# Attention with its weighings and output projections issued in halves

### What does this kernel compute?

```python
def attention(q, k, v, mask):                # q = layernorm(x); k = v = ctx
    qh, kh, vh = heads(q @ Wq.T + bq), heads(k @ Wk.T + bk), heads(v @ Wv.T + bv)
    attn = where(mask, einsum('bhqd,bhkd->bhqk', qh, kh) * 16 ** -0.5, -inf)
    out = einsum('bhqk,bhkd->bhqd', softmax(attn), vh)
    return merge(out) @ Wo.T + bo
x = x + attention(layernorm(x), ctx, ctx, mask)
x = x + ffn(layernorm(x))                    # ffn: bitlinear gate and up, relu(g)**2 * u, bitlinear down
```

### What was edited?

`weigh` and `project_out` take a half as argument. The second weighing of the step before, at unit 1, is issued in halves at units 0 and 1; the first weighing of the step, at unit 6, in halves at units 5 and 6; each half waits for only the exponentials it reads. The output projection goes from unit 3 to units 3 and 4. On VectorE the residual goes from unit 3 to 4 and the statistics from unit 4 to 5. The turn of ternary weights in odd steps goes from unit 6 to 7.

```diff
--- before.py
+++ after.py
@@ -853,20 +853,20 @@
                                     q_stack[0:K_EXP, slot, h, :], start=True, stop=True)
                 ins.then_inc(exp_scores, 1)
 
-            def weigh(s, hg):
-                pe.wait_ge(exp_done, s.val(UNITS, 4 * hg + 4))
-                if hg == 0:
+            def weigh(s, hg, kt):
+                pe.wait_ge(exp_done, s.val(UNITS, 4 * hg + 2 * kt + 2))
+                if hg == 0 and kt == 0:
                     pe.wait_ge(v_aug_ready, s.div(2, 1, 1))
                     if s.i is not None or s.c >= 1:
                         pe.wait_ge(o_tr_ready, s.val())
                 half, vslot = s.mod(2), s.mod(4) // 2
-                for kt in range(2):
-                    for h4 in range(4):
-                        ins = pe.matmul(bank(4)[32 * h4:32 * h4 + 32, hg * S:(hg + 1) * S],
-                                        v_aug[:, vslot, kt, half * HH + hg * 4 + h4, :],
-                                        probs[:, 4 * hg + 2 * kt + h4 // 2, (h4 % 2) * S:(h4 % 2 + 1) * S],
-                                        start=(kt == 0), stop=(kt == 1))
-                ins.then_inc(pv_done, 1)
+                for h4 in range(4):
+                    ins = pe.matmul(bank(4)[32 * h4:32 * h4 + 32, hg * S:(hg + 1) * S],
+                                    v_aug[:, vslot, kt, half * HH + hg * 4 + h4, :],
+                                    probs[:, 4 * hg + 2 * kt + h4 // 2, (h4 % 2) * S:(h4 % 2 + 1) * S],
+                                    start=(kt == 0), stop=(kt == 1))
+                if kt == 1:
+                    ins.then_inc(pv_done, 1)
 
             def turn_o(s):
                 pe.wait_ge(o_tr_ready, s.val(1, 1))
@@ -895,13 +895,14 @@
                                            attn[:, qt, eh * P:(eh + 1) * P], identf[:, :])
                 ins.then_inc(attn_turned, 1)
 
-            def project_out(b):
+            def project_out(b, halves=range(2)):
                 pe.wait_ge(attn_tr_ready, b.val(1, 1))
-                for qt in range(2):
+                for qt in halves:
                     for eh in range(EH):
                         ins = pe.matmul(bank(7)[:, qt * E:(qt + 1) * E], attn_tr[:, eh, qt * P:(qt + 1) * P],
                                         w_tr[:, W_O, eh, :], start=(eh == 0), stop=(eh == EH - 1))
-                ins.then_inc(projected, 1)
+                    if qt == 1:
+                        ins.then_inc(projected, 1)
 
             def turn_ternary(n):
 
@@ -922,23 +923,23 @@
                     exp_unit(s, u)
                     if ahead:
                         max_unit(s + 2, u)
-                    if u == 1 and n >= 1:
-                        weigh(s + -1, 1)
+                    if u in (0, 1) and n >= 1:
+                        weigh(s + -1, 1, u)
                     if u == 2 and n + 1 < STEPS_B:
                         turn_max(s + 1)
                     if u == 3 and n + 1 == STEPS_B:
                         turn_x(At(0))
                     if u == 2 and not odd and n in TURN_STEPS:
                         turn_ternary(TURN_STEPS.index(n))
-                    if u == 3 and odd and n >= 3:
-                        project_out(At(n // 2 - 1))
+                    if u in (3, 4) and odd and n >= 3:
+                        project_out(At(n // 2 - 1), (u - 3,))
+                    if u in (5, 6):
+                        weigh(s, 0, u - 5)
                     if u == 5 and n >= 1:
                         turn_o(s + -1)
                     if u == 5 and n + 1 == STEPS_B:
                         inner(At(0), 0, relu_read, gate_done)
-                    if u == 6:
-                        weigh(s, 0)
-                    if u == 6 and odd and n in TURN_STEPS:
+                    if u == 7 and odd and n in TURN_STEPS:
                         turn_ternary(TURN_STEPS.index(n))
                     if u == 6 and n == 3:
                         pe.wait_ge(abs_summed, 3)
@@ -1014,7 +1015,8 @@
             pe.wait_ge(v_stored, CHUNKS)
             for n in range(STEPS_B):
                 step(n)
-            weigh(At(STEPS_B - 1), 1)
+            weigh(At(STEPS_B - 1), 1, 0)
+            weigh(At(STEPS_B - 1), 1, 1)
             inner(At(0), 1, hid_ready, up_done)
             turn_o(At(STEPS_B - 1))
             turn_x(At(1))
@@ -1222,15 +1224,15 @@
                 for u in range(UNITS):
                     if ahead:
                         take_max(s + 2, u)
-                    if u == 4 and s.mod(2) == 1 and tail:
+                    if u == 5 and s.mod(2) == 1 and tail:
                         dve.wait_ge(x2_ready, batch.val(1, 1))
                         statistics(batch)
-                    if u == 5 and early:
+                    if u == 6 and early:
                         dve.wait_ge(bn_ready, EARLY // 2)
                         moments(slice(0, EARLY))
                     if u == 7 and s.mod(2) == 1 and tail:
                         furthest(batch)
-                    if u == 3 and s.mod(2) == 1 and tail:
+                    if u == 4 and s.mod(2) == 1 and tail:
                         residual(batch)
                     if u == 6 and not first:
                         normalise_o(s + -1)
```

### What did one profiled run look like?

The page is one execution under the profiler, slowest core; times in us unless marked ns, Lnnn a source line. Parts: engine busy times, 40 slices in busy tenths (PEclk is TensorE's granted clock), DMA queues, the critical chain, the costliest instruction groups (busy, mean ns, idle before and its releaser), DMA issues.

```text
span 289.1 us, 5872 instructions
## 1 busy us (share of the span) xinstructions
PE 245.0 (85%) x1881; PEld 151.2 (52%) x1890; DVE 216.6 (75%) x426; ACT 182.1 (63%) x293; POOL 119.9 (41%) x201
## 2 busy tenths in 40 slices
PE   1896999799799999999999999988878584888853
PEld 0553455477455666756666666645434342444432
DVE  0569876668777789796969787765459997899992
ACT  2272755730466757666777867686599583888850
POOL 9211234422022225575755321246226851666431
PEclk9999799979889999999999999999999997999999
DMA  6977999996025434344352343000000010011101
GB/s 160 355 249 216 280 302 284 228 227 217 0 57 119 107 92 110 79 114 111 93 121 67 93 103 87 1 3 1 2 0 18 22 37 18 19 36 36 36 28 44
DMA packets 44808, 30.15 MB, mean 104 GB/s; under 512 B 3936, under 2 KB 44528, under 8 KB 44784
## 3 DMA queue, kind: packets, MB, share of 16 engines
q1 hardware_dynamic: 44224, 29.84, 38.2%
q10 hardware_dynamic: 560, 0.01, 0.1%
HBM read 21.31 MB, written 8.39 MB: 103 GB/s over the span
## 4 chain that ended last, share of the span: by engine, by line
PE 44%; DVE 18%; issue 13%; DMA 6%; ACT 6%; SPq 6%; POOL 5%; DVEq 1%; POOLq 0%; ACTq 0%
PE banks L852 8%; PE banks L865 7%; PE banks L829 7%; PE banks L796 5%; PE banks L1006 4%; DVE q_stack L1273 4%; PE banks L902 4%; SPq L349 3%; DMA q_parts<-split 2%; POOL xn L552 2%; DMA c_in<-in_ctx 2%; DMA q_stack<-max_parts 2%; DVE neg_max L1152 2%; PE banks L878 2%; PE banks L784 1%
## 5 line engine op out<-in xcount | busy, mean ns | idle before, releaser
L661 ACT ACTIVATE split<-banks 128x512 f32<-128x512 f32 x128 | 72.9, 594 | 47.4 <-PE banks L852 46.7
L1152 DVE TENSOR_REDUCE neg_max<-banks 128x2 f32<-128x512 f32 x128 | 84.6, 686 | 20.2 <-PE banks L829 19.1
L852 PE MATMUL banks<-q_stack,k_stack 99*128 99x256 bf16 x256 | 49.9, 278 | 4.7 <-DVE v_all L1122 1.9
L829 PE MATMUL banks<-k_stack,q_stack 97*128 97x256 bf16 x256 | 50.4, 279 | 2.2 <-DVE neg_max L1152 2.2
L965 PE MATMUL banks<-c_tr,c_in 128*128 128x512 bf16 x119 | 32.0, 389 | 16.6 <-DVE q_stack L1273 9.5
L865 PE MATMUL banks<-split,xn 128*32 128x256 f32 x512 | 34.3, 386 | 0.7 <-ACT split L661 0.7
L852 PEld LDWEIGHTS banks<-q_stack,k_stack 99*128 99x128 bf16 x256 | 20.2, 99 | 25.5 <-ACT split L661 12.6
L552 POOL TENSOR_SCALAR xn<-k_stack 128x1024 bf16<-128x1024 f32 x16 | 16.7, 1046 | 36.6 <-ACT k_stack L724 36.6
L829 PEld LDWEIGHTS banks<-k_stack,q_stack 97*128 97x128 bf16 x256 | 25.0, 100 | 9.4 <-DVE neg_max L1152 3.4
L444 POOL TENSOR_SCALAR split<-rest 128x512 bf16<-128x512 f32 x16 | 11.7, 736 | 34.8 <-DVE rest L1110 34.7
L965 PEld LDWEIGHTS banks<-c_tr,c_in 128*128 128x128 bf16 x128 | 10.3, 99 | 29.6 <-DVE q_stack L1273 12.3
(11 more groups left out here) (123 smaller groups left out, 417.4 us busy)
## 6 DMA issues: line engine op xcount, KB each, us to landing
k_parts<-split SPq DMA_DIRECT2D x8, 384.0 KB, 3.8
k_stack<-k_parts SPq DMA_DIRECT2D x16, 192.0 KB
k_stack<-k_parts SPq DMA_DIRECT2D x48, 64.0 KB
q_parts<-split SPq DMA_DIRECT2D x8, 384.0 KB, 4.9
q_stack<-q_parts SPq DMA_DIRECT2D x16, 192.0 KB
q_stack<-q_parts SPq DMA_DIRECT2D x48, 64.0 KB
c_in<-in_ctx SPq DMA_DIRECT2D x4, 512.0 KB, 8.2
x_all<-in_x SPq DMA_DIRECT2D x4, 512.0 KB, 9.0
```

The costliest lines, as they stand in the source:

```text
L661: act.activation(probs[:, u, :], bank(2 + u % 2), ACT.Exp, scale=SCALE).then_inc(exp_done, 1)
L829: ins = pe.matmul(bank(max_bank(s, u))[:, k * S:(k + 1) * S], q_stack[0:K_MAX, slot, h, qt * P:(qt + 1) * P], k_stack[0:K_MAX, slot, h, :] ...
L852: ins = pe.matmul(bank(2 + u % 2)[:, k * S:(k + 1) * S], k_stack[0:K_EXP, slot, h, kt * P:(kt + 1) * P], q_stack[0:K_EXP, slot, h, :], sta ...
L1152: dve.tensor_reduce(neg_max[:, s.mod(2), u // 4, 2 * (u % 4):2 * (u % 4) + 2], bank(max_bank(s, u)).rearrange("p (k n) -> p k n", k=2), AX ...
```

### What were the times without the change?

| | before |
|---|---|
| median of three runs | 291.77 us |
| profiled execution, its own time | 290.92 us |
| its span | 289.1 us |
| TensorE matmul busy | 245.0 us (85%) |
| VectorE busy | 216.6 us (75%) |
| ScalarE busy | 182.1 us (63%) |
| GpSimd busy | 119.9 us (41%) |
| mean granted TensorE clock | 0.976 |
| weighing, 512 passes, busy | 34.3 us |
| exponential scores, 256 matmuls, busy | 49.9 us |
| maximum scores, 256 matmuls, busy | 50.4 us |

### What was expected?

TensorE was taken to set the pace, busy 19.89 of 20 us. From 291.77 us, 8 + 0.7 - 3 - 1 - 1.5 = about +3 us gave 295.0 us, range 289.5 to 298.0.

### Did it help?

The kernel now needs 1.9% more time.

The kernel with the change takes 298.77 us, the median of ten runs (295.82 to 300.90), against 292.38 us for the kernel before in ten runs (290.80 to 294.09). The ratio is 1.0187, with a 95% interval of 1.0148 to 1.0226: it is slower by about 5.5 us.

The account below looks back on a forecast made before the run.

Parts of the forecast that it names:

- each weighing pays twice for entering and leaving the strips: On TensorE, each of 32 split weighings enters and leaves the 32-column strips twice, about 0.25 us extra each: about +8 us.
- a later centring may hold it at the last unit: nothing either way: VectorE no longer stands waiting for a projection, but later centring may hold it at the last unit: no net change.
- 3 us from waits for ScalarE: In runs of score units TensorE waits less for exponentials: two waits, 0.4 us in two steps, over seven pairs: -3 us.
- 1.5 us of slack behind the transfer queue: Every fourth step a unit waits for the maxima's load; about 0.5 us of added matrix time vanishes there, three times: -1.5.
- Its gap of 0.2 us between two units: At the weight load at 156.05, idle for 0.31 us, 0.2 us shows on the matmuls; two such waits counted in two steps.
- the last weighing: It waits 0.69 us for the last exponential; half of it can now go ahead: -0.5 us.
- The further 0.5 us forecast for the last steps: As much gain again as at the last weighing, in the last steps: another -0.5 us.
- the projection: Splitting the output projections may add 0.1 us at each of seven: +0.7 us.
- The opposite case of the forecast: Half-weighings' entry and drain hidden beside score units: about -4.5 us, 287.3 us; chance of over 1% faster 0.22.

Follow-up runs that it names:

- the first experiments: The first four follow-ups: whole weighings again, the turning first, and only the second or only the first weighing split; the kernel before took 290.97 us beside them.

### Why was the prediction right and wrong?

The kernel became slower, as forecast, but by 5.5 us by the ratio of the runs (1.0187; medians 298.77 against 292.38 us), where 3 us were forecast, and the time lies above the range of 289.5 to 298.0 us.

**The main cause is splitting the weighings.** With them whole again, and the halves of the projection and the later residual, statistics and ternary turn kept, the kernel could not be told from the one before: 291.92 us against 290.97 us on the same chip, ratio 0.9921 (0.9825 to 1.0018). Whole times spread by several us, so the parts are measured on a stretch at full clock: five pairs of steps, from the output projection of step 3 to that of step 13. The changed kernel needs 87.44 us there, the one with whole weighings 81.15 us and the kernel before 82.25 us. The split costs in two ways.

**Right: each weighing pays twice for entering and leaving the strips.** A weighing runs as passes on four strips of 32 columns of TensorE, between matmuls of full width; one entry with the way back out is called a visit here. The forecast had 0.25 us for each of 32 additional visits. There are 31, as the two halves of the last weighing are issued together. A half-weighing adds 0.67 us between its neighbours and a whole one 1.10 us, so a visit costs 0.24 us; 20 of them in five pairs are 4.8 us, the larger part even after what they take out of other waits: with both halves of the first weighing behind unit 6, where the second cost is absent, the stretch was still 3.87 us longer than with whole weighings. The Trainium skill, in "TensorEngine Tiling (Array Packing)", section Key Properties, says that a change of the tiling mode drains the engine; the traces agree, as the 0.24 us appear at every visit between full-width matmuls. No run separated a drain from other costs of a visit, such as the weight loads of the strips.

**Wrong: VectorE's part, "a later centring may hold it at the last unit: nothing either way".** This is the step that failed. The forecast looked at VectorE's later centring. That later work did no harm: the kernel with whole weighings has it too. The forecast did not look at what the half-weighing had been covering. In every even step TensorE turns (transposes) the attention result of a batch, which VectorE has to finish first. Between the last scores of unit 6 and this turn TensorE used to have a whole weighing and a unit to do, 1.78 us, and VectorE needs 1.79 us there (a reduction of 0.69, a reciprocal of 0.25, a product of 0.42, and the passing on between engines). With half of the weighing moved ahead of unit 6, TensorE is done 0.46 us too early and waits. With both halves put behind unit 6, the wait was gone, and the five pairs took 85.02 us instead of 87.44: 2.4 us, which the forecast did not have. In the whole kernel six of the seven such turns wait; the last, at step 14, where VectorE has no row maxima to take, does not. That makes about 2.9 us, an estimate from the 0.48 us of a pair.

**Wrong size: the gains.** The forecast had 3 us from waits for ScalarE and 1.5 us of slack behind the transfer queue, of which about 3.5 us fall in the five pairs. Taking the visits (4.8 us) and the new wait (2.4 us) together gives 7.2 us, and the stretch grew by 5.2 us: about 2 us came back. The gaps between the starts of TensorE's matmuls, added up over the stretch, agree roughly: 3.7 us before and, the new wait left out, 1.4 us after. About 1.1 us of what came back has nothing to do with the weighings, since the kernel with whole weighings has it too. The forecast took single places and multiplied them. Its gap of 0.2 us between two units, counted twice in two steps, comes seven times in the five pairs of the kernel before, not ten, and three times in the kernel after.

**Right, as far as it was measured: the last weighing.** It was to gain 0.5 us, as half of it need not wait for the last exponential. Its wait of 0.69 us is gone from the trace, and from the start of the last scores to what follows the weighing it is 1.65 us instead of 2.08, 0.43 us less. The further 0.5 us forecast for the last steps were not measured by themselves.

**Wrong, and small: the projection.** Splitting it was put at +0.7 us. A half takes 0.87 us and the whole took 1.73: nothing.

So in five pairs: forecast 5.5 of cost less 3.5 of gain, 2 us; measured 4.8 + 2.4 - 2.0 = 5.2 us. Of the 3.2 us between the two, the missed wait is 2.4 us and the gain that did not come 1.5 us, less 0.7 us of cost forecast too high. The opposite case of the forecast, that entering and leaving the strips would be hidden beside the neighbouring units, did not happen in any trace, wherever the halves were put (and the gains that it was to leave, by the forecast's own terms, are 5.5 us, or 4.8 with the split projections, and not 4.5); part of the cost was made up for by shorter waits elsewhere.

Another explanation of the wait fell too: that half a weighing had come ahead of the turning of the last step's result at unit 5. With this turning put first again, the same 1.8 us of waits stayed in the trace and the kernel took 1.0199 of before (1.0104 to 1.0294).

What is still open is the share of the first and last steps, outside the stretch that was compared. The two profiled spans, 289.1 and 297.2 us, differ by 3.4 us ahead of the stretch, 5.2 us in it and -0.5 us behind it, but the 3.4 us hold a longer time at a low clock as well as six visits and one new wait, and whole runs differ by 4 us and more among themselves, too much to divide it.

### What carries over to other kernels?

Where TensorE sets the pace, splitting a block of narrow-strip matmuls to even out the flow to other engines costs the entry and the way out once more for each part, here 0.24 us; the full-width matmuls of the projection, between other full-width ones, were split for nothing. Before moving work out of a place, look at what another engine does meanwhile for the step that comes next: the weighing was also the cover for 1.79 us of VectorE's work, and an engine that "arrives just in time" in the profile has no slack to give. And a gain from waits should be added up over the whole stretch, from the starts of the matmuls, and not multiplied up from two places; the table of waits alone misses the short ones.

### What did the runs show of the hardware?

Ahead of attention TensorE has little to do for a while, in most traces at about 74 to 76 us, and soon after it the granted clock falls to about 0.50, that is 1.2 GHz, in six of the eight traces, but for a varying time. The windows of the kernel after (us, busy time of each engine, clock, DMA):

```profile
74.00:76.00 2.00, 0.29 (x3) 0.27 (x4) 1.65 (x2) 0.00 (x0) 0.43 (x2) 1.00 0.00 0
76.00:78.00 2.00, 1.89 (x14) 0.92 (x13) 1.56 (x3) 1.68 (x3) 0.00 (x0) 0.79 0.00 0
78.00:80.00 2.00, 2.00 (x11) 1.42 (x11) 1.25 (x3) 1.42 (x3) 0.00 (x0) 0.50 0.00 0
80.00:82.00 2.00, 2.00 (x14) 0.64 (x12) 1.24 (x2) 0.63 (x2) 0.00 (x0) 0.50 0.02 4
82.00:84.00 2.00, 2.00 (x15) 0.64 (x13) 0.69 (x1) 0.60 (x1) 0.00 (x0) 0.51 0.00 0
84.00:86.00 2.00, 2.00 (x23) 1.09 (x25) 1.32 (x3) 1.34 (x3) 0.72 (x3) 1.00 0.22 67
```

and those of the kernel before that answer to them:

```profile
76.00:78.00 2.00, 1.89 (x17) 1.15 (x15) 1.58 (x3) 1.68 (x3) 0.00 (x0) 0.97 0.00 0
78.00:80.00 2.00, 2.00 (x11) 1.45 (x10) 1.52 (x3) 1.54 (x4) 0.00 (x0) 0.50 0.00 0
80.00:82.00 2.00, 2.00 (x22) 0.92 (x20) 1.55 (x3) 1.09 (x2) 0.00 (x0) 0.68 0.02 4
82.00:84.00 2.00, 1.97 (x22) 1.17 (x20) 1.20 (x2) 1.42 (x3) 0.33 (x2) 1.00 0.06 19
```

At 82 to 84 us the first still has 0.51 and the second 1.00. In the trace of the kernel with the halves parted by one exponential unit the clock stayed at 1.00 from 72 to 86 us although TensorE was busy for only 0.88 us between 76 and 78, and in that of the kernel before with only the first weighing split it stayed too, with 0.50 us busy there. The kernel with whole weighings, as fast as the one before, had the long stretch as well, so it is not an effect of the change. It is one reason why the two profiled spans differ by 8.1 us (297.2 and 289.1) and the times by only 5.5. Single runs of one kernel lie some microseconds apart, and this goes roughly with the clock: of the 19 runs of the kernel before beside the first experiments, the one with the highest mean clock, 0.992, took 287.51 us and the one with the lowest, 0.958, took 293.70 us. That the stretch ahead of attention makes the difference in these runs is not shown, as they have no trace. For that reason the comparison above was made on a stretch at full clock, where the five pairs come out with a resolution that the whole times do not have.
